# First self attention: its weights loaded during the first cross attention, split by ScalarE and VectorE

**Profile.** How to read it: one execution, slowest core, us unless ns; L and a number is a source line. 1 busy time by engine, 2 the same in 40 slices (tenths; PEclk the granted TensorE clock), 3 DMA queues, 4 the chain that set the end, 5 groups by cost and what they waited for, 6 DMA issues and landing times. The chain is left out here.

```text
span 1927.6 us, 36824 instructions
## 1 busy us (share of the span) xinstructions
PE 1715.6 (89%) x12429; PEld 1485.5 (77%) x12430; DVE 1260.4 (65%) x3206; ACT 847.5 (44%) x1949; POOL 535.1 (28%) x615
## 2 busy tenths in 40 slices
PE   4999999999999999996899678899797898737998
PEld 3999999998999899994677568889553455536997
DVE  6888888887888788885466456445344588832332
ACT  3666666665666565662443134443232333402232
POOL 3111111111111111113233363455211555321111
PEclk8999999999999999997899869999898999858999
DMA  4121212221112112222000010000652300192110
GB/s 124 47 62 61 61 59 61 58 58 44 59 57 60 46 53 61 62 61 77 1 0 0 1 45 12 12 23 0 194 175 67 135 1 0 44 335 73 49 53 26
DMA packets 86049, 116.54 MB, mean 60 GB/s; under 512 B 10332, under 2 KB 58503, under 8 KB 85769
## 3 DMA queue, kind: packets, MB, share of 16 engines
q1 hardware_dynamic: 82794, 107.49, 18.1%
q0 software_dynamic: 2384, 6.31, 0.9%
q10 hardware_dynamic: 720, 0.79, 0.2%
HBM read 97.48 MB, written 13.28 MB: 57 GB/s over the span
## 5 line engine op out<-in xcount | busy, mean ns | idle before, releaser
L477 ACT CAST x_e_T_hi<-x_e_T_ps 128x384 fp32r<-128x384 f32 x256 | 110.5, 483 | 230.4 <-PE x_e_T_ps L324 230.4
L108 POOL TENSOR_SCALAR x_rstd<-x_mv 128x1 f32<-128x1 f32 (+1 forms) x71 | 19.4, 273 | 668.4 <-DVE x_mv L84 668.3
L124 DVE TENSOR_TENSOR x_e_T_lo<-x_e_T_ps,x_e_T_hi 128x384 fp32r<-128x384 f32 x256 | 130.9, 552 | 75.2 <-ACT x_e_T_hi L477 74.1
L485 ACT ACTIVATE x_e<-x_s_ps,x_neg_max 128x320 f32<-128x320 f32 x258 | 136.0, 527 | 92.5 <-DVE x_neg_max L586 88.4
L336 PE MATMUL x_s_ps<-x_xn_T_hi,x_qk_hi 128*128 128x320 f32 x516 | 172.9, 335 | 4.0 <-DVE x_qk_lo L124 4.0
L336 PE MATMUL x_s_ps<-x_xn_T_hi,x_qk_lo 128*128 128x320 f32 x516 | 161.9, 314 | 0.0
L336 PE MATMUL x_s_ps<-x_xn_T_lo,x_qk_hi 128*128 128x320 f32 x516 | 161.6, 313 | 0.0
L411 PE MATMUL x_u_ps<-x_e_T_hi,x_xn_hi 128*128 128x256 f32 x512 | 151.0, 317 | 0.0
L586 DVE TENSOR_REDUCE x_neg_max<-x_s_ps 128x1 f32<-128x320 f32 x258 | 125.4, 486 | 23.9 <-PE x_s_ps L336 22.5
L411 PE MATMUL x_u_ps<-x_e_T_hi,x_xn_lo 128*128 128x256 f32 x512 | 132.4, 281 | 0.0
L2632 ACT ACTIVATE m_xT<-m_bank,m_b 128x128 f32 x184 | 49.9, 383 | 158.9 <-PE m_bank L2585 158.9
(11 more groups left out here) (431 smaller groups left out, 4908.1 us busy)
## 6 DMA issues: line engine op xcount, KB each, us to landing
m_w<-L_ffn_W SPq DMA_DIRECT2D x16, 1024.0 KB, 15.1
x_wq_raw<-w SPq DMA_DIRECT2D x34, 256.0 KB, 3.5
x_raw<-ctx SPq DMA_DIRECT2D x66, 128.0 KB, 2.1
x_wv<-w SPq DMA_DIRECT2D x32, 256.0 KB, 3.0
x_wo<-w SPq DMA_DIRECT2D x32, 256.0 KB, 2.7
x_wk<-w SPq DMA_DIRECT2D x32, 256.0 KB, 2.9
x_keys_T<-ctx_T SPq DMA_DIRECT2D x4, 2048.0 KB, 10.0
x_rows<-ctx SPq DMA_DIRECT2D x4, 2048.0 KB, 15.8
```

What stands on the lines that cost most here:

```text
L108: step.wait(nc.gpsimd.tensor_scalar(rstd[:, 0:n], mv[:, 0:n, 1], EPS, 1.0, ALU.add, ALU.mult))
L124: return eng.tensor_tensor(lo, x, hi.bitcast(F32), ALU.subtract)
L477: nc.scalar.copy(e_T[0][:, :, h, :], e_T_ps[:, h, 0:3 * P].rearrange("p (c n) -> p c n", c=3)).then_inc(e_T_hi, 1)
L485: nc.scalar.activation(e[:, h, :], s_ps[:, h, 0:ALLK], ACT.Exp, bias=neg_max[:, h:h + 1], accum_out=total[:, h:h + 1]).then_inc(exp_ready, 1)
```

**Starting point.**

| what | before |
|---|---|
| median of 3 executions | 1933.37 us (1928.43 to 1933.71) |
| profiled execution | 1929.31 us, span 1927.6 us |
| busy share of the span | TensorE 89%, VectorE 65%, ScalarE 44%, GpSimd 28% |
| stage of the first self attention | 876.5 to about 1108 us |
| its first load issued, last load issued | 876.46 us, 884.98 us |
| norm of x (xh) on VectorE | 880.89 to 882.27 us |
| first copy of xT, first exponent on ScalarE | 884.33 us, 889.40 us |
| first cast of a weight on VectorE | 892.31 us |
| remainders on GpSimd | 893.26 to 906.04 us |
| granted TensorE clock, 897 to 903 us, 903 to 912 us | 0.86, 0.53 |

**Reference program.**

```python
x = x + xattn_0(ctx, layernorm(x))
# self attention 0, on x' = layernorm(x):
qkv = x' @ Wqkv + bqkv                    # q, k, v
qp, kp = elu(q) + 1, elu(k) + 1           # phi
attn = (qp @ (kp^T @ v)) / (qp @ sum(kp) + 1e-6)
z = layer_norm(x' + attn, g1, b1)
x = x + layer_norm(z + (silu(z @ Wg + bg) * (z @ Wu + bu)) @ Wd + bd, g2, b2)
```

**Patch.** All loads of the stage are issued in the cross attention, by the sync engine, right after the last of x. One semaphore counts them. In the self attention ScalarE waits for it and casts the four pieces before it copies xT; VectorE subtracts the four remainders after the norm of x and before phi; GpSimd's part of the split is gone. The tiles for the raw weights and biases are held during the cross attention too.

```diff
+def prefetch_attention_0(nc, ctx, a):
+    early = dict(wqkv=sb("wqkv", [P, C, 3 * D]), wg=sb("wg", [P, C, FFN]), wu=sb("wu", [P, C, FFN]), wd=sb("wd", [P, FC, D]),
+                 bqk=sb("bqk", [P, 4]), bg=sb("bg", [P, FC]), bu=sb("bu", [P, FC]))
...
+    loaded = ctx.enter_context(nc.semaphore("s0_weights_loaded"))
+    LOADS = 5 + 6 + 4 + 1
+    def load(sp):
+        sp.dma_start(early["wqkv"][:, :, :], a["L0_attn_Wqkv"].rearrange("(c p) n -> p c n", p=P)).then_inc(loaded, 16)
...
+    return early, load, loaded, 16 * LOADS
 # cross_attention_0, sync engine
                 load_w(wq_raw, 0, 1, wq_loaded)
                 load_x(4, TILES, x_rest)
+                prefetch(sp)
                 for jj in range(LOOP):
                     body(0, jj)
 # self_attention_0, GpSimd
                 invert(0, 0)
-                for n, (raw, hi, lo) in enumerate(W_PARTS):
-                    pool.wait_ge(w_hi, n + 1)
-                    remainder(nc.gpsimd, lo, raw, hi).then_inc(w_lo, 1)
                 invert(1, 0)
                 invert(0, 1)
-                pool.wait_ge(gains_loaded, 16 * 10)
                 shift_z(0)
 # self_attention_0, VectorE
                 x_norm(0)
-                dve.wait_ge(w_loaded, 16 * 4)
-                for raw, hi, _ in W_PARTS:
-                    nc.vector.tensor_copy(hi, raw).then_inc(w_hi, 1)
+                for n, (raw, hi, lo) in enumerate(W_PARTS):
+                    dve.wait_ge(w_hi, n + 1)
+                    remainder(nc.vector, lo, raw, hi).then_inc(w_lo, 1)
+                dve.wait_ge(loaded, all_loaded)
                 phis(0)
-                dve.wait_ge(gains_loaded, 16 * 10)
                 values(0)
 # self_attention_0, TensorE
                 turn_x(0)
-                pe.wait_ge(qkv_loaded, 16 * 2)
+                pe.wait_ge(loaded, all_loaded)
                 queries_keys(0)
 # self_attention_0, ScalarE
+                act.wait_ge(loaded, all_loaded)
+                for raw, hi, _ in W_PARTS:
+                    nc.scalar.copy(hi, raw).then_inc(w_hi, 1)
                 keep(xT, 2, x_turned, 1, xT_ready)
-                act.wait_ge(qkv_loaded, 16 * 2)
                 exponents(0)
-                act.wait_ge(gains_loaded, 16 * 10)
```

More of the change, by code:

```diff
@@ L152, in constants, with cross_attention_0 @@
     return k
-def cross_attention_0(nc, a, k, x_sb):
+def cross_attention_0(nc, a, k, x_sb, prefetch):
     ctx = ExitStack()
@@ L816, in width, with sb, self_attention_0 @@
     return min(P, FFN - P * f)
-def self_attention_0(nc, a, k, x_sb):
+def prefetch_attention_0(nc, ctx, a):
+    def sb(name, shape):
+        return ctx.enter_context(nc.sbuf_tensor("s0_" + name, shape, F32))
+    full, short = P * (FC - 1), width(FC - 1)
+    qkv_bias = a["L0_attn_bqkv"]
+    early = dict(wqkv=sb("wqkv", [P, C, 3 * D]), wg=sb("wg", [P, C, FFN]), wu=sb("wu", [P, C, FFN]), wd=sb("wd", [P, FC, D]),
+                 bqk=sb("bqk", [P, 4]), bg=sb("bg", [P, FC]), bu=sb("bu", [P, FC]))
+    for n in ("bv", "bd", "g1", "b1", "g2", "b2"):
+        early[n] = sb(n, [P, D])
+    loaded = ctx.enter_context(nc.semaphore("s0_weights_loaded"))
+    LOADS = 5 + 6 + 4 + 1
+    def load(sp):
+        sp.dma_start(early["wqkv"][:, :, :], a["L0_attn_Wqkv"].rearrange("(c p) n -> p c n", p=P)).then_inc(loaded, 16)
+        sp.dma_start(early["bqk"][:, :], qkv_bias[0:4 * P].rearrange("(c p) -> p c", p=P), allow_slow_non_contiguous=True).then_inc(loaded, 16)
+        sp.dma_start(early["bv"][:, :], row(qkv_bias)[:, 4 * P:6 * P].to_broadcast([P, D])).then_inc(loaded, 16)
+        for name in ("bd", "g1", "b1", "g2", "b2"):
+            sp.dma_start(early[name][:, :], row(a["L0_attn_" + name]).to_broadcast([P, D])).then_inc(loaded, 16)
+        for name in ("bg", "bu"):
+            sp.dma_start(early[name][:, 0:FC - 1], a["L0_attn_" + name][0:full].rearrange("(f p) -> p f", p=P), allow_slow_non_contiguous=True).then_inc(loaded, 16)
+            sp.dma_start(early[name][0:short, FC - 1:FC], a["L0_attn_" + name][full:FFN].rearrange("(p f) -> p f", f=1), allow_slow_non_contiguous=True).then_inc(loaded, 16)
+        sp.dma_start(early["wg"][:, :, :], a["L0_attn_Wg"].rearrange("(c p) n -> p c n", p=P)).then_inc(loaded, 16)
+        sp.dma_start(early["wu"][:, :, :], a["L0_attn_Wu"].rearrange("(c p) n -> p c n", p=P)).then_inc(loaded, 16)
+        sp.dma_start(early["wd"][:, 0:FC - 1, :], a["L0_attn_Wd"][0:full, :].rearrange("(f p) n -> p f n", p=P)).then_inc(loaded, 16)
+        sp.dma_start(early["wd"][0:short, FC - 1, :], a["L0_attn_Wd"][full:FFN, :]).then_inc(loaded, 16)
+    return early, load, loaded, 16 * LOADS
+def self_attention_0(nc, a, k, x_sb, early, loaded, all_loaded):
     ctx = ExitStack()
@@ L833, in self_attention_0 @@
         bank = [ctx.enter_context(nc.psum_tensor(f"s0_bank{i}", [P, 512], F32)) for i in range(8)]
-        wqkv, wg, wu = sb("wqkv", [P, C, 3 * D]), sb("wg", [P, C, FFN]), sb("wu", [P, C, FFN])
-        wd = sb("wd", [P, FC, D])
+        wqkv, wg, wu, wd = (early[n] for n in ("wqkv", "wg", "wu", "wd"))
         w_gu = parts("w_gu", [P, 2, C, FC * P])
         w_down = parts("w_down", [P, FC, D])
-        bqk = sb("bqk", [P, 4])
-        bg, bu = sb("bg", [P, FC]), sb("bu", [P, FC])
-        bv, bd, g1, b1, g2, b2 = (sb(n, [P, D]) for n in ("bv", "bd", "g1", "b1", "g2", "b2"))
+        bqk, bg, bu, bv, bd, g1, b1, g2, b2 = (early[n] for n in ("bqk", "bg", "bu", "bv", "bd", "g1", "b1", "g2", "b2"))
         same_batch = sb("same_batch", [P, P])
@@ L851, in self_attention_0 @@
         stats, mv, rstd = sb("stats", [P, 3, G4, 6]), sb("mv", [P, 3, G4, 2]), sb("rstd", [P, 3, G4])
-        qkv_loaded, w_loaded, gains_loaded, cleared, mask_ready = sem("qkv_loaded"), sem("w_loaded"), sem("gains_loaded"), sem("cleared"), sem("mask_ready")
+        cleared, mask_ready = sem("cleared"), sem("mask_ready")
         stat_ready, rstd_ready = [sem(f"stat_ready{n}") for n in range(3)], [sem(f"rstd_ready{n}") for n in range(3)]
@@ L873, in self_attention_0 @@
         with nc.Block() as block:
[L875 to L889, removed]
             @block.gpsimd
@@ L2771, in perceiver @@
         k = constants(nc, ctx)
-        cross_attention_0(nc, a, k, x_sb)
-        self_attention_0(nc, a, k, x_sb)
+        with ExitStack() as held:
+            early, prefetch, loaded, all_loaded = prefetch_attention_0(nc, held, a)
+            cross_attention_0(nc, a, k, x_sb, prefetch)
+            self_attention_0(nc, a, k, x_sb, early, loaded, all_loaded)
         experts_0(nc, a, k, x_sb)
```

**Effect.** New time over old: 0.9966, so close to no change.

| | before | after |
|---|---|---|
| median of 7 executions | 1928.60 us (1924.66 to 1933.71) | 1921.75 us (1920.99 to 1925.15) |
| profiled execution, its span | 1929.31 us, 1927.6 us | 1925.08 us, 1923.3 us |

The ratio after to before is 0.9966, 95% interval 0.9952 to 0.9980: the changed kernel is faster by 0.34%, and the medians lie 6.9 us apart. Executions of the kernel before differ by about 9 us, so the stage is read from the traces, one of each kernel, where most instructions repeat to some hundredths of a microsecond.

A forecast was written before the change was run, and what follows sets the result against it. The prediction took TensorE's wait for phi, late behind VectorE's weight casts, as the cost on the path: 3.8 us of wait plus 1.8 and 1.9 us of clock, 7.5 us off 1933.4, gives about 1926 us, range 1920 to 1932.

The forecast's parts named there:

- TensorE waits 3.8 us for phi, and the change removes it: First round of self attention: weights product starts at about 898.85 us instead of 902.65, behind the values; 3.8 us gained.
- The wait also costs the clock, 1.8 and 1.9 us: First round: without the gap TensorE keeps its higher clock, halving weights product and product with v; another 1.8 and 1.9 us.
- The new loads cost the cross attention nothing: Cross attention: next transfer is issued only at 46.14 us, so no delay; opposite case about 5 us, slower given 0.05.
- Casts and remainders fit, at an estimated 4 to 5 us on each engine, in time that is free: Before phi: the split takes 4 to 5 us each, within some 7 us free on ScalarE and about 8 on VectorE.
- VectorE is busy casting until 900.2 us, and so phi is late: First round before: cast of Wd holds VectorE from 893.88 to 900.20 us, phis follow, TensorE idles 3.81 us.
- The chain behind is unchanged, so all of it lasts: Behind the first round's two products: nothing changes, so the whole sum of 3.8 to 7.5 us is kept.
- 1926 us: Whole kernel: forecast time with the clock staying up, 7.5 us below 1933.4; range 1920 to 1932 us.
- the gain is over 0.3%: Whole kernel: faster by over 0.3%, given a chance of 0.57.
- A gain of 3.8 us, the wait alone: Whole kernel: only TensorE's wait is gained, 3.8 us, which would be within 0.3%; within given 0.38.

**Why the prediction was nearly right, and what it left unseen.**

The main cause: in the kernel before, GpSimd's subtraction of the weights' remainders held VectorE's casts of Wd, so that phi came late and TensorE waited 3.81 us for it; the wait also cost TensorE its higher clock for the next two products. One added wait, which lets GpSimd start behind phi and changes nothing else, brought 0.25% (ratio 0.9975, 0.9962 to 0.9987) and a first round, from VectorE's first instruction of the stage to its reading of the last denominator of the attention, of 26.75 us instead of 34.40; the change as made gives 26.54 us and 0.34% (0.9952 to 0.9980). In the kernel before, one cast of VectorE and, from then on, GpSimd's remainders ran like this, while the next two casts took from 893.88 to 900.20 us:

```profile
893.10 0.87 DVE L1055 CAST s_w_gu_hi<-s_wu 128x1364 fp32r<-128x1364 f32 x1
893.26 3.41 POOL L124 TENSOR_TENSOR s_w_gu_lo<-s_wg,s_w_gu_hi 128x1364 fp32r<-128x1364 f32 x1 [12.41 <-DVE s_w_gu_hi L1055]
896.63 3.41 POOL L124 TENSOR_TENSOR s_w_gu_lo<-s_wu,s_w_gu_hi 128x1364 fp32r<-128x1364 f32 x1
```

- **TensorE waits 3.8 us for phi, and the change removes it: right.** The weights product started 26.0 us into the stage before and 21.8 us after, with no idle time ahead of it. Of the 4.2 us, 3.8 are the wait; most of the rest is the queries and keys, which took 9.60 us instead of 9.84.
- **The wait also costs the clock, 1.8 and 1.9 us: right.** The weights product fell from 3.78 to 1.95 us, the product with v from 3.80 to 2.01. The granted clock from the start of the first to the end of the second was 0.50 before and 1.00 after. With four spare products put into the wait, and phi still late, both were as short (1.97 and 2.01 us, at a clock of 1.00); with phi delayed again in the changed kernel, 3.19 us of idle time brought 3.78 and 3.79 us back, at 0.50. These lengths are those of the two levels, 1.2 and 2.4 GHz. The Trainium skill, "TensorE: Matmul & The Clock Gate", section "HAM oscillation — how this bites in real kernels", says that a wait between bursts of products throttles the array again, so that the next burst starts slow; the trace agrees, with 3.78 against 1.95 us.
- **The new loads cost the cross attention nothing: right as far as the traces show.** They were issued from 20.7 to 33.9 us, and the next transfer left at 46.07 us instead of 46.14. The self attention, which follows it, began at 876.9 to 878.7 us in three traces with early loads and at 876.4 to 878.0 in four without, so a cost of about a microsecond further on would not be seen.
- **Casts and remainders fit, at an estimated 4 to 5 us on each engine, in time that is free: right.** ScalarE's casts took 4.0 us from first start to last end and left 3.8 us before its copy of xT; VectorE's remainders took 4.8 us and left 3.7 us before the first phi.
- **VectorE is busy casting until 900.2 us, and so phi is late: the step that missed the cause.** The prediction took the 6.3 us row of Wd's casts as VectorE's own work and does not mention GpSimd. The cast of 1364 columns before it takes 0.87 us, which makes 6.3 us for two casts of 1280 and 256 columns suspect: with GpSimd kept away they take 1.01. The 5.3 us between are GpSimd. Where GpSimd's remainders were moved behind phi, with the loads issued as late as before, the casts ended 17.2 us into the stage (23.6 before) and nothing waited. That the change took this cause away together with the casts is luck, as far as the prediction goes. Late loads mattered in that they made the held casts run into phi's time: with the loads early and the split left on VectorE and GpSimd, the first round was as short (26.43 us) and the time no higher than with the whole change (1921.36 us against 1928.15 before, ratio 0.9974, 0.9959 to 0.9989). Either cure alone is enough. Moving the split to ScalarE and VectorE without the early loads is not: ScalarE then holds xT back until it has cast, the first round grew by 2.6 us, and the time did not fall (ratio 1.0007, 0.9995 to 1.0019).
- **The chain behind is unchanged, so all of it lasts: a little off.** The first round gained 7.86 us against a forecast of 7.5, and the stage 7.03. At the start of the last round, where z is turned, the kernel after was 9.3 us ahead, and this round gave 2.2 us back. TensorE waited 3.65 us there for VectorE's hT (the gated values in front of the down products), instead of 2.13, and at the same distance from the stage's end, while the down products begin, the granted clock was 1.00 before and 0.72 after (the rows below, first before, then after: TensorE's row with its wait; then the stretch, busy time and count of each engine, clock, DMA share, GB/s). The faster first round is not the reason: a clock of 0.72 and a wait of 3.6 to 3.7 us also stand in the other kernels built on the changed one, even where phi was delayed again, or where the loads were late; 1.00 and 2.0 us stand in both kernels built on the one before, whose first rounds had become faster. What the first group shares is the tiles held through the cross attention and the one semaphore for the loads; which of them matters, if either does, was not tested.
- **1926 us: 4 us high, from the base.** The forecast took 7.5 us off 1933.4, the median of the first three executions; over seven the kernel before has 1928.6. The difference forecast, 7.5 us, stands beside 6.9 us between the medians, but the interval of the ratio allows 3.9 to 9.3 us, so that they lie this close is partly luck. Nor do the times settle that the gain is over 0.3%, as the prediction held more likely: the interval is 0.20 to 0.48%. A gain of 3.8 us, the wait alone, lies at its edge; the clock's share is shown by the rows.

```profile
1071.42 0.50 PE L116 MATMUL s_bank<-s_zT_hi,s_w_gu_hi 128*128 128x512 f32 x1 [2.13 <-DVE s_hT L1003]
1064.17 0.80 PE L116 MATMUL s_bank<-s_zT_hi,s_w_gu_hi 128*128 128x512 f32 x1 [3.65 <-DVE s_hT L1012]
```

```profile
1084.08:1090.08 6.00, 3.80 (x27) 3.15 (x26) 0.74 (x1) 1.81 (x3) 2.69 (x3) 1.00 0.00 0
```

```profile
1079.11:1085.11 6.00, 4.72 (x24) 4.40 (x25) 0.57 (x1) 0.92 (x2) 2.50 (x2) 0.72 0.00 0
```

**What to carry to other kernels.**

When a row is several times longer than its neighbours of the same operation and size, look at what ran beside it before taking its length as its cost: here GpSimd's work off the critical path held VectorE's work on it, and one wait, to order the two, took as much off the first round as early loads and a move to other engines (7.65 against 7.86 us). A short wait of TensorE should be priced with the products behind it: here 3.8 us of idle time cost another 3.6 us. Work put in front of an engine's critical operation, as the casts in front of xT, is free only if its data is already there: with the weights loaded late, the same casts made the first round 2.6 us longer.

**What the runs showed of the hardware.**

Which of VectorE and GpSimd waits when both work on weights in SBUF differed between two kernels that began alike. In the kernel before, GpSimd's first remainder started 0.16 us behind the start of VectorE's second cast and took 3.41 us, and VectorE's next casts were held: 3479 ns for the one of 1280 columns and 2920 ns for that of 256. With the loads early, and the split on the same two engines, these started with the same offset of 0.16 us, yet the casts took 821 and 278 ns and the remainder 4316 ns; there it was the first phi that was held, 2976 ns instead of 692. The groups by line of VectorE's casts before, and with the loads early, and of phi there (min, median and max in ns):

```profile
L1055 DVE CAST s_w_down_hi<-s_wd x2: 2920/3200/3479, 893.9 to 897.3; 128x1280 fp32r<-128x1280 f32 x1, 42x256 fp32r<-42x256 f32 x1
```

```profile
L1068 DVE CAST s_w_down_hi<-s_wd x2: 278/550/821, 884.0 to 884.7; 128x1280 fp32r<-128x1280 f32 x1, 42x256 fp32r<-42x256 f32 x1
L979 DVE SCALAR_TENSOR_TENSOR s_phi<-s_ex,s_pos x16: 677/692/2976, 891.0 to 1022.1; 128x512 f32<-128x512 f32 x16
```

The Trainium skill, "SBUF — State Buffer", section "Who interferes with whom", says that a copy or cast of VectorE in its two-port mode, or an operation of it with two inputs in SBUF beside one of GpSimd that reads SBUF, contends with GpSimd for a shared pair of ports, and that whichever comes first has the pair for its whole instruction while the other stands still. The trace of the kernel before agrees: a held cast of 3479 ns is its own 821 ns and 2.66 us of standing still beside a remainder of 3.41 us; with the remainders moved behind phi the two casts take 1.01 us together, and the first remainder 2.86. With the loads early it agrees less plainly: there the cast that started at 884.00 us went ahead of a remainder that starts at 883.39 in the trace. What decides who comes first when one engine's work follows without a gap and the other is already waiting, the two traces with equal offsets do not show.
